# First stage stores transposed tiles in place of residuals; attention splits the loaded tiles and makes the residual from the input; VectorE interleaves groups

## The chip, the cores and the metric

The kernel runs on one core of one Trainium2 chip. The metric is the device time of one execution in microseconds, of which less is better; the time before is the median of three runs. Rows come from one profiled execution of the same kernel. A comparison of two kernels on the chip can tell about 0.2% of this time, some 4 us, from no change.

## The reference, cut to what matters

The inputs are 8192 tokens of 512 floats. Each is normalized; the result goes through windowed attention, which itself normalizes once more (root mean square) and adds its own input back, and through a mixture of 128 experts, two per token, with room for 128 tokens per expert. The sum with the input is the output.

```python
def reference(x, g, Wqkv, Wo, wg, we):
    xn = layernorm(x)
    # attention on xn: rms norm, 16 heads of 32, window of 128: keys (i, i + 128] of the previous and own block
    h = rms(xn) * g @ Wqkv -> q, k, v -> softmax(q k / sqrt(32), masked) v @ Wo
    attn = xn + h
    # experts on xn: logits xn @ wg, top two by softmax, position in the expert by order, dropped beyond 128
    y = g1 * yb[idx1] + g2 * yb[idx2]        # yb = buf (128 experts x 128 slots) @ we
    return x + attn + y                      # = (x + xn) + h + y
```

In the kernel, x + xn is written as x * rplus + nbias_x, with rplus = 1 + 1/sd and nbias_x = -mean/sd for each token. The doubly normalized row, which attention and the experts read, is xa = x * inv[1] + nbias.

## The kernel before, in words

There are three stages in one program, one after the other, and the instruction stream of each engine is written out by hand: the order in which instructions stand in an engine's function is the order in which that engine runs them, with waits on semaphores between engines. Nothing reorders them.

**First stage (norms and routing).** The 64 tiles of 128 tokens are worked in 16 groups of four (TB = 4); a loop body (`norm_body`) has two groups, h = 0 and 1. For each group VectorE takes bn_stats of four tiles (`spread`, L1038), aggregates, asks ScalarE for a root (`root_of`, L860, a logarithm and an exponential) and refines it to the factors (`factors`, L1051). ScalarE writes the normalized tiles xa (`norms`, L842), POOL writes the residual tiles x + xn into ysb (`norm_tiles`, L422), and SP stores both to memory (L311 and L313) and loads the x tile of two groups later behind them (L316). PE transposes xa (L603), ScalarE copies the transposed tile to xT1 (L873, two buffers), and PE makes the gate's logits (L612). One group later VectorE takes the best two experts of each token (`rank`, L1073: MAX8, indices, masks), PE counts positions (L632 to L637), VectorE reads them and makes one-hot rows (`place`, L1100), and PE adds to the table of token numbers (L646). ScalarE, between tiles, sums exponentials (`sums`, L893, after tile 1), makes `mask_id` (`put_ids`, L884, after tile 2) and, at the end of the group, runs root_of and keep_logits. VectorE's order in a body is rank of the previous group, spread of the group two ahead, place of the previous group, factors of the group two ahead; within each, a small operation waits for the one before it (`chain.settle`).

**Experts.** For 128 experts POOL gathers 128 rows of xa by index, PE transposes them and multiplies by the expert's matrix, and ScalarE copies and stores the result.

**Attention.** The 64 tiles are worked in 32 pairs; a body has two pairs, h = 0 and 1, and a pair has eight steps s. In every step PE makes scores of step s + 2 (L756), values of step s - 1 (L778), transposed probabilities of step s (L788), and then the units that the list SCHEDULE gives: "kq" (keys and queries of the next pair), "v" (values), "wo" (the output product) and "xT". The xT unit (steps 1 and 5) has PE transpose one tile of xa of two pairs later into a PSUM bank (L720); ScalarE rounds it to xT_hi (L959) and VectorE takes the rest as xT_lo (L1237), so that products can be made of three passes. VectorE merges scores (L1261 to L1268), inverts the sums (L1277), takes the split of the output (L1281), combines the expert rows into acc (`combine_first`, L1284; `combine_second`, L1291) and adds the output product (L1247). POOL scales the probabilities (L485), masks their transpose (L490), takes differences of values (L496) and gathers expert rows. SP loads xa (`load_xa3`, L345) and acc, from the stored residual (`load_acc`, L348), and stores acc. PROJECTION (L552) is the lead-in that fills pair 0 and part of pair 1.

```python
        SCHEDULE = [
            [("kq", 0, 0), ("kq", 0, 1)],
            [("xT", 0, 0), ("wo", 1, 0)],
            [("kq", 0, 2), ("kq", 0, 3)],
            [("kq", 1, 0), ("kq", 1, 1)],
            [("kq", 1, 2), ("kq", 1, 3)],
            [("xT", 1, 0), ("wo", 0, 0)],
            [("v", 0, 0)],
            [("v", 1, 0)],
        ]
```

## Time and profile before

| | |
|---|---|
| runs | 1976.56, 1975.64, 1973.45 us; median 1975.64 |
| profiled execution | 1971.1 us, of which the span 1969.4 |
| busy in the span | PE 1879.4 us (95%), VectorE 1229.6 (62%), POOL 1082.9 (55%), ScalarE 954.3 (48%) |
| moved by DMA | 340.60 MB, 173 GB/s over the span |
| first stage | to about 211 us |
| experts | about 211 to 722 us |
| attention | from 722 us to the end; a steady body takes 75.9 us |

PE is TensorE, PEld its weight loads, DVE is VectorE, ACT ScalarE, POOL GpSimd and SP SyncE. Times are microseconds from the start of the span; "mean ns" in a grouped row is the mean of one instruction, "x" the number of them, and in brackets stands how long the engine was idle just before and who released it. Busy shares over the whole span mix three stages with different limits and are read stage by stage.

### The profile page before, as it was taken

The page shows a single profiled execution, that of the slowest core. Times are in us where ns is not written, and L with a number is a line of the kernel's source. Part 1 is how long each engine was busy: PE and PEld are TensorE (multiplying, and loading weights), DVE is VectorE, ACT ScalarE, POOL GpSimd, SP SyncE. Part 2 cuts the span into 40 slices and gives each one's busy share as a digit, 9 for nine tenths or more (in the row PEclk, how much of TensorE's full clock was granted, in tenths as well). Part 3 has the DMA queues.
Part 4 walks back from the last instruction along what each step waited for, and adds up shares of the span by engine and source line. Part 5 has one row for each costly group of instructions (what it writes and reads, how often), then busy time and mean ns, then how long its engine had stood idle before and what let it go on. Part 6 is the DMA issues. An engine that isn't in the chain of part 4 may idle for free.

```text
span 1969.4 us, 45894 instructions
## 1 busy us (share of the span) xinstructions
PE 1879.4 (95%) x14628; PEld 1353.0 (69%) x14628; DVE 1229.6 (62%) x2452; ACT 954.3 (48%) x3135; POOL 1082.9 (55%) x1242
## 2 busy tenths in 40 slices
PE   5777799999999999999999999999999999999996
PEld 5666455554555567787777777778777777877774
DVE  6888333223111117777777777778777777778775
ACT  6777232111111115555555555565565655555554
POOL 4444333232223215766676676676766666666765
PEclk9999899999999999999999999999999999999998
DMA  9896599999999962122121221211222122121210
GB/s 336 307 324 233 176 405 407 395 405 391 406 404 403 402 260 60 60 66 79 65 69 59 85 69 53 91 59 64 70 74 69 59 85 69 54 90 57 66 59 34
DMA packets 113132, 340.60 MB, mean 173 GB/s; under 512 B 14016, under 2 KB 14016, under 8 KB 96576
## 3 DMA queue, kind: packets, MB, share of 16 engines
q1 hardware_dynamic: 74176, 239.37, 32.3%
q0 software_dynamic: 20480, 67.13, 10.6%
q10 hardware_dynamic: 18432, 33.56, 4.4%
q8 instruction: 22, 0.36, 0.1%
q14 instruction: 22, 0.18, 0.0%
HBM read 256.12 MB, written 83.89 MB: 173 GB/s over the span
## 4 chain that ended last, share of the span: by engine, by line
PE 35%; issue 28%; POOL 26%; DVE 7%; ACT 1%; POOLq 1%; DMA 1%; DVEq 0%; SPq 0%; ACTq 0%
PE score_ps L687 22%; POOL probs L485 14%; PE bank L708 6%; POOL rows L511 5%; POOL v_change L496 3%; PE score_ps L678 3%; POOL pT_prev L490 2%; DVE bn L1043 1%; PE score_ps L756 1%; PE bank L788 1%; PE bank L778 1%; DVE idx L1083 1%; DVE onehot L1110 1%; POOLq L39 1%; POOL slot_now L509 1%
## 5 line engine op out<-in xcount | busy, mean ns | idle before, releaser
L997 ACT ACTIVATE probs<-merged,nmx 128x128 f32<-128x128 f32 x1024 | 399.2, 391 | 169.2 <-DVE nmx L1268 165.9
L687 PE MATMUL score_ps<-wexp,xT 128*128 128x512 f32 x1024 | 462.8, 595 | 1.5 <-DVE xT L1168 1.5
L490 POOL TENSOR_TENSOR pT_prev<-pT_all,keep_prev 128x512 f32<-128x512 f32 x256 | 299.8, 1171 | 272.6 <-ACT pT_all L976 272.5
L485 POOL TENSOR_TENSOR probs<-probs,rsum 128x512 f32<-128x512 f32 x256 | 315.5, 1232 | 42.2 <-DVE rsum L1277 42.2
L1168 DVE COPY xT<-score_ps 128x512 f32<-128x512 f32 x128 | 88.5, 692 | 383.3 <-PE score_ps L678 383.1
L687 PEld LDWEIGHTS score_ps<-wexp,xT 128*128 128x128 f32 x1024 | 187.1, 193 | 187.2 <-issue 187.2
L708 PE MATMUL bank<-xT_hi,wqkv_hi 128*128 128x256 f32 x1024 | 300.6, 294 | 2.5 <-DVE xT_lo L1237 2.2
L976 ACT ACTIVATE pT_all<-bank 128x512 f32<-128x512 f32 x256 | 153.0, 598 | 301.2 <-PE bank L788 300.6
L708 PE MATMUL bank<-xT_hi,wqkv_lo 128*128 128x256 f32 x1024 | 289.6, 283 | 0.0
L708 PE MATMUL bank<-xT_lo,wqkv_hi 128*128 128x256 f32 x1024 | 289.3, 282 | 0.0
L924 ACT ACTIVATE ysb<-score_ps 128x512 f32<-128x512 f32 x128 | 76.3, 596 | 417.9 <-PE score_ps L687 417.9
L1261 DVE COPY merged<-score_ps 128x512 f32<-128x512 f32 x256 | 176.8, 690 | 84.4 <-PE score_ps L756 69.2
L708 PEld LDWEIGHTS bank<-xT_hi,wqkv_hi 128*128 128x128 f32 x1024 | 194.6, 190 | 2.9 <-DVE xT_lo L1237 2.3
L708 PEld LDWEIGHTS bank<-xT_lo,wqkv_hi 128*128 128x128 f32 x1024 | 194.6, 190 | 0.0
L708 PEld LDWEIGHTS bank<-xT_hi,wqkv_lo 128*128 128x128 f32 x1024 | 194.4, 190 | 0.0
L1266 DVE COPY_PREDICATED merged<-above,score_ps 128x512 f32<-128x512 int8 x256 | 190.7, 745 | 5.2
L997 ACT ACTIVATION_READ_ACCUMULATOR probs<-merged,nmx 128x1 f32 x1024 | 191.5, 187 | 0.0
L511 POOL DMA_INDIRECT rows<-yb_rows,slot_now x128 | 129.8, 1014 | 102.7 <-POOL slot_now L509 98.1
L756 PE MATMUL score_ps<-k_sb,q_sb 32*128 32x256 f32 x2048 | 183.7, 428 | 2.2 <-DVE merged L1266 1.6
L1268 DVE TENSOR_REDUCE nmx<-merged 128x4 f32<-128x512 f32 x256 | 175.7, 686 | 8.8
L471 POOL DMA_INDIRECT rows<-xa_rows,idx_now x128 | 124.6, 973 | 101.8 <-POOL idx_now L469 97.6
L788 PE MATMUL bank<-ident,probs 128*128 128x128 f32 x1024 | 168.8, 288 | 2.6 <-POOL probs L485 2.6
(160 smaller groups left out, 3229.7 us busy)
## 6 DMA issues: line engine op xcount, KB each, us to landing
wexp<-in_L_ffn_we SPq DMA_DIRECT2D x128, 1024.0 KB, 8.1
yb_rows<-ysb ACTq DMA_DIRECT2D x128, 256.0 KB, 7.9
x<-in_L_attn_x SPq DMA_DIRECT2D x64, 256.0 KB, 4.3
xpx_rows<-ysb SPq DMA_DIRECT2D x64, 256.0 KB, 3.4
xa<-xa_rows SPq DMA_DIRECT2D x32, 512.0 KB, 5.0
acc<-xpx_rows SPq DMA_DIRECT2D x64, 256.0 KB, 4.7
out<-acc SPq DMA_DIRECT2D x64, 256.0 KB, 2.2
xa_rows<-rows SPq DMA_DIRECT2D x32, 256.0 KB, 4.0
```

Source lines behind the costliest of these rows:

```text
L485: gp.tensor_tensor(part, part, rsum[:, s % 2, :].unsqueeze(2).to_broadcast([P, 4, P]), ALU.mult).then_inc(probs_scaled, 1)
L490: gp.tensor_tensor(pT_prev[:, s % 2, :], pT_all[:, s % 2, :], keep_prev[:, :], ALU.mult).then_inc(pT_made, 1)
L511: apart(gp.indirect_dma_start(y[:, a, :], None, yb_rows[:, :], bass.IndirectOffsetOnAxis(ap=slot_now[:, a, c:c + 1], axis=0))).then_inc(ar ...
L687: ins = mm(y_ps[b % 2][:, :], rowsT[:, b % 2, k, :], wexp[:, b, k, :], start=(k == 0), stop=(k == KT - 1))
L708: ins = mm(dst, a(k), b(k), start=(k == 0 and p == 0), stop=(k == KT - 1 and p == 2))
L756: ins = mm(score_ps[:, hh, 0:2 * P], q_sb[rows_h, h, grp, a * P:(a + 1) * P], k_sb[rows_h, grp, keys], start=True, stop=True, tile_positio ...
L788: ins = nc.tensor.transpose(pT_ps[:, hh * P:(hh + 1) * P], probs[:, s % 2, hh * P:(hh + 1) * P], ident[:, :])
L976: sc.activation(pT_all[:, s % 2, :], pT_ps[:, :], ACT.Copy).then_inc(pT_copied, 1)
L997: ins = sc.activation(probs[:, s % 2, hh * P:(hh + 1) * P], merged[:, s % 2, hh * P:(hh + 1) * P], ACT.Exp, bias=nmx[:, s % 2, hh:hh + 1], ...
L1261: chain.did(ve_.tensor_copy(now, cur_ps))
L1266: apart(ve_.copy_predicated(now, above[:, :, :], prev_ps)).then_inc(score_read, 1)
L1268: ve_.tensor_reduce(nmx[:, s % 2, :], now, AX.X, ALU.max, negate=True).then_inc(nmx_made, 1)
```

## The change

The first stage no longer makes or stores the residual. ScalarE copies the transposed tile into ysb (four buffers in place of two), from where PE makes the logits, and SP stores it to memory as xT_tiles, one group later in SP's order. rplus and nbias_x are kept for all tiles. Attention loads these transposed tiles; ScalarE rounds them straight from the loaded tile (`round_xT`), VectorE subtracts from the loaded tile (`take_off_xT`), and PE's xT units are gone, which leaves 12 units per pair. acc is loaded from the input, and ScalarE turns it into the residual in place (`residual`), which VectorE's first combination waits for. In the first stage VectorE's operations of two groups are interleaved, the factors have two buffers, ScalarE's sums and root_of both stand after tile 2 and put_ids after the tiles, and PE counts positions after tile 3 instead of tile 2. POOL keeps only count_group there.

```diff
-    xpx_rows = nc.dram_tensor("xpx_rows", [T, D], F32, kind="Internal")
+    xT_tiles = nc.dram_tensor("xT_tiles", [T, D], F32, kind="Internal")
...
-        rowsT, xa1, xp1 = xT1, (rows, xa_odd), ysb
+        rowsT, xa1 = xT1, (rows, xa_odd)
+        xTa = [ysb[:, j, :].rearrange("p (k c) -> p k c", k=KT) for j in range(TB)]
...
+            def store_xT(n, j):
+                wait(sp, xT_made, n + 1)
+                sp.dma_start(xT_tiles[bass.ds(n * P, P), :], ysb[:, j, :]).then_inc(xT_out[j], 16)
+
             def norm_body(i):
                 for h in range(2):
                     for j in range(TB):
                         n = (i * 2 + h) * TB + j
+                        if not (is_first(i) and h == 0):
+                            store_xT(n - TB, j)
                         wait(sp, xa_made, n + 1)
                         sp.dma_start(xa_rows[bass.ds(n * P, P), :], xa1[h][:, j, :]).then_inc(xa_out[h][j], 16)
-                        wait(sp, xpx_made, n + 1)
-                        sp.dma_start(xpx_rows[bass.ds(n * P, P), :], xp1[:, j, :]).then_inc(xpx_out[j], 16)
...
-                sp.dma_start(acc[:, slot, :], xpx_rows[bass.ds(n * P, P), :]).then_inc(acc_in[slot], 16)
+                sp.dma_start(acc[:, slot, :], x_rows[bass.ds(n * P, P), :]).then_inc(acc_in[slot], 16)
...
-                    wait(sp, xT_tr, pair * 2 + 2)
-                    load_xa3(pair + 2, h)
+                    wait(sp, xT_split, pair * 2 + 2)
+                    load_xT3(pair + 2, h)
...
-            def norm_tiles(i, h):
...
-            [("xT", 0, 0), ("wo", 1, 0)],
+            [("wo", 1, 0)],
...
-            [("xT", 1, 0), ("wo", 0, 0)],
+            [("wo", 0, 0)],
...
-                        if j == 2 and not (is_first(i) and h == 0):
+                        if j == 3 and not (is_first(i) and h == 0):
                             positions(*group_back(i, h))
...
-                if kind == "xT":
-                    if a == 0:
-                        wait(pe, xa3_in[h], (body_of[0] + 2) * 16)
-                    for k in range(KT):
-                        ins = nc.tensor.transpose(dst[:, k * P:(k + 1) * P], strided(xa3[:, h, a, :], k), ident[:, :])
-                    ins.then_inc(xT_tr, 1)
...
-                    wait(act, logits_done, n - 1)
-                    sc.activation(xT1[:, j % 2, :, :], t_ps[j % 2][:, :], ACT.Copy).then_inc(xT_made, 1)
+                    wait(act, logits_done, n + 1 - TB)
+                    wait(act, xT_out[j], g * 16)
+                    sc.activation(xTa[j], t_ps[j % 2][:, :], ACT.Copy).then_inc(xT_made, 1)
                     if not (is_last(i, NG) and h == 1):
                         norms(i, h + 1, j)
-                    if j == 1 and not (is_first(i) and h == 0):
-                        sums(*group_back(i, h))
-                    if j == 2 and not (is_first(i) and h == 0):
-                        put_ids(*group_back(i, h))
-                if not is_last(i, NG):
-                    root_of(g + 2)
+                    if j == 2:
+                        if not (is_first(i) and h == 0):
+                            sums(*group_back(i, h))
+                        if not is_last(i, NG):
+                            root_of(g + 2, h)
+                if not (is_first(i) and h == 0):
+                    put_ids(*group_back(i, h))
                 keep_logits(g, h)
...
+            def round_xT(a, pair, k):
+
+                h = h_now[0]
+                wait(act, xT3_in[h], k * 16 + 16)
+                wait(act, v_done, pair * 2 - 2)
+                sc.activation(xT_hi[:, h, :, a * P:(a + 1) * P], xT3[:, h, a, :], ACT.Copy).then_inc(xT_hi_made, 1)
+
+            def residual(n, slot, k):
+
+                wait(act, acc_in[slot], k * 16 + 16)
+                sc.activation(acc[:, slot, :], acc[:, slot, :], ACT.Identity, bias=nbias_x[:, bass.ds(n, 1)],
+                              scale=rplus[:, bass.ds(n, 1)]).then_inc(resid_made, 1)
...
                         copy_pT(i, h, s)
...
+                        if s in (1, 5) and not is_last(i, NB):
+                            round_xT(s // 4, pair + 2, i + 1)
                         if not (is_last(i, NB) and h == 1 and s >= 6):
                             exps(i, h, s + 2)
                         for uu, unit in units:
-                            if unit[0] != "xT" and unit_exists(unit, i, h):
+                            if unit_exists(unit, i, h):
                                 read_unit(unit, uu, pair)
+                        if s == 2:
+                            residual(pair * 2 + 1, 2 * h + 1, i)
+                        if s == 6 and not (is_last(i, NB) and h == 1):
+                            residual(pair * 2 + 2, (2 * h + 2) % 4, i + h)
...
             def norm_body(i):
                 for h in range(2):
                     g = i * 2 + h
-                    if not (is_first(i) and h == 0):
-                        rank(*group_back(i, h))
-                    if not is_last(i, NG):
-                        chain = Chain(dve, stat_step, (g + 2) * STATS)
-                        spread(i + 1, h, chain)
-                    if not (is_first(i) and h == 0):
-                        place(*group_back(i, h))
-                    if not is_last(i, NG):
-                        factors(g + 2, chain)
...
+                        best_two(bi, bh, route)
+                    if ahead:
+                        statistics(i + 1, h, 0, stats)
+                        statistics(i + 1, h, 1, stats)
+                    if ranked:
+                        best_experts(bh, route)
+                    if ahead:
+                        statistics(i + 1, h, 2, stats)
+                        statistics(i + 1, h, 3, stats)
+                    if ranked:
+                        choices(bi, bh, route)
+                    if ahead:
+                        aggregates(h, stats)
+                        variances(h, stats)
+                    if ranked:
+                        masks(bi, bh, route)
+                    if ahead:
+                        refine_square(g + 2, h, stats)
+                        refine_product(h, stats)
+                        refine_root(h, stats)
+                        factors(g + 2, h, stats)
+                    if ranked:
+                        own_positions(bi, bh)
+                        place(bi, bh, 0)
+                        place(bi, bh, 1)
...
+            def take_off_xT(a, pair):
+                h = h_now[0]
+                wait(dve, xT_hi_made, pair * 2 + a + 1)
+                cols = slice(a * P, (a + 1) * P)
+                ve_.tensor_tensor(xT_lo[:, h, :, cols], xT3[:, h, a, :].rearrange("p (k c) -> p k c", k=KT),
+                                  xT_hi[:, h, :, cols].bitcast(F32), ALU.subtract).then_inc(xT_split, 1)
...
-                wait(dve, acc_in[slot], i * 16 + 16)
+                wait(dve, resid_made, n + 1)
...
+                        if s in (1, 5) and not is_last(i, NB):
+                            take_off_xT(s // 4, pair + 2)
```

The small functions named in VectorE's new order (`statistics`, `aggregates`, `variances`, the three `refine` steps, `best_two`, `best_experts`, `choices`, `masks`, `own_positions`) are the lines of spread, factors, rank and place cut into pieces, with the same operations. The lead-in of attention rounds and subtracts pair 0 before its first products, and pair 1 and the first residual after its last value product.

## Rows read from the trace of the kernel before

**Rows 1.** Busy time by stretch: us, then PE, PEld, DVE, ACT, POOL, granted clock, DMA, GB/s.

```profile
25.45:62.70 37.25, 29.08 (x192) 24.63 (x191) 31.96 (x118) 28.40 (x70) 17.92 (x22) 0.86 1.04 398
62.70:110.78 48.08, 35.75 (x277) 31.35 (x276) 41.78 (x156) 37.95 (x94) 21.37 (x28) 1.00 0.86 293
...
1000.00:1200.00 200.00, 200.00 (x1972) 157.58 (x1972) 152.39 (x251) 115.98 (x429) 138.85 (x143) 1.00 0.22 70
```

**Rows 2.** Waits in 800 to 1900 us: who waited for whom, us in total, times, longest.

```profile
ACT pT_all L976 <- PE bank L788: 267.1, 173, 2.3
...
PE bank L788 <- POOL probs L485: 0.3, 1, 0.3
```

**Rows 3.** Busy time by stretch: an attention step with an xT unit, one without.

```profile
1057.89:1062.96 5.07, 5.07 (x46) 3.75 (x45) 3.89 (x7) 3.49 (x15) 3.58 (x6) 1.00 0.19 52
...
1081.97:1086.56 4.59, 4.59 (x42) 3.26 (x41) 4.05 (x6) 1.95 (x8) 3.01 (x3) 1.00 0.50 137
```

**Rows 4.** Timeline of DVE and POOL in attention; the last row is from the first body.

```profile
1061.51 0.68 DVE L1237 TENSOR_TENSOR xT_lo<-bank,xT_hi 128x512 fp32r<-128x512 f32 x1
...
1052.23 0.74 DVE L1296 SCALAR_TENSOR_TENSOR acc<-rows,w,acc 128x512 f32<-128x512 f32 x1
...
1065.96 1.31 DVE L1289 SCALAR_TENSOR_TENSOR acc<-rows,w,acc 128x512 f32<-128x512 f32 x1
...
1061.61 1.03 POOL L485 TENSOR_TENSOR probs<-probs,rsum 128x512 f32<-128x512 f32 x1
...
1066.67 1.50 POOL L485 TENSOR_TENSOR probs<-probs,rsum 128x512 f32<-128x512 f32 x1
...
761.94 3.75 DVE L1289 SCALAR_TENSOR_TENSOR acc<-rows,w,acc 128x512 f32<-128x512 f32 x1
```

**Rows 5.** ACT: its timeline late in a pair; its norms, grouped, of the first stage.

```profile
1088.47 0.60 ACT L976 ACTIVATE pT_all<-bank 128x512 f32<-128x512 f32 x1 [1.13 <-PE bank L788]
...
L851 ACT ACTIVATE xa_odd<-x,nbias,inv 128x512 f32<-128x512 f32 x24 | 19.3, 806 | 3.9 <-DVE nbias_x L1065 3.3 <-DVE nbias L1063 0.6
```

**Rows 6.** Timeline of PE in attention's first body.

```profile
748.76 0.75 PE L720 MATMUL bank<-ident,xa 128*128 128x128 f32 x4 [1.76 <-ACT v_sb L969]
```

**Rows 7.** Timeline of DVE and ACT in the first stage, one group's steps.

```profile
102.94 2.48 DVE L1043 BATCH_NORM_STATS2 bn<-x 128x6 f32<-128x512 f32 x4
...
106.12 1.29 DVE L1106 TENSOR_REDUCE own_all<-bank 128x512 f32 x2
107.33 1.28 DVE L1110 TENSOR_TENSOR onehot<-iota_own,own_all 128x512 fp32r<-128x512 f32 x2
108.90 0.17 DVE L1056 SCALAR_TENSOR_TENSOR tmp<-inv 128x8 f32<-128x8 f32 x1 [0.29 <-DVE onehot L1110]
...
110.78 0.88 DVE L1080 MAX8 top<-logit_now 128x8 f32<-128x128 f32 x4 [0.60 <-DVE ir L1068]
...
112.83 0.14 DVE L1084 SCALAR_TENSOR_TENSOR nmax<-top,ir 128x4 f32 x1
...
101.41 0.49 ACT L900 ACTIVATE junk_z<-logit_now,nmax,ir 128x128 f32<-128x128 f32 x1 [1.45 <-DVE nmax L1084]
...
103.33 0.58 ACT L873 ACTIVATE xT<-score_ps 128x512 f32<-128x512 f32 x1
...
107.29 0.20 ACT L862 ACTIVATE log_ve<-ve 128x8 f32<-128x8 f32 x1
107.52 0.21 ACT L864 ACTIVATE inv<-log_ve 128x8 f32<-128x8 f32 x1
```

**Rows 8.** Timeline of DVE: MAX8 of group 14.

```profile
192.94 0.87 DVE L1080 MAX8 top<-logit_now 128x8 f32<-128x128 f32 x4 [2.19 <-ACT logit_now L858]
```

**Rows 9.** DMA issues: x in 25 to 62 and 62 to 110 us; residuals, whole page.

```profile
x<-in_L_attn_x SPq DMA_DIRECT2D x13, 256.0 KB, 7.0
...
x<-in_L_attn_x SPq DMA_DIRECT2D x16, 256.0 KB, 3.2
...
xpx_rows<-ysb SPq DMA_DIRECT2D x64, 256.0 KB, 3.4
```

More of the change, by code:

```diff
@@ L196, in telephone_moe @@
         v_change = sb("v_change", [P, 2, D])
[L197 removed]
+        xT3 = sb("xT3", [P, 2, 2, D])
         acc = sb("acc", [P, 4, D])
@@ L331, in _ @@
             norm_body(NG - 1)
+            for j in range(TB):
+                store_xT(NT - TB + j, j)
             def expert_loads(i):
@@ L569, in unit_index @@
             kind, a, c = unit
-            if kind == "xT":
-                return pair * 2 + 4 + a
             if kind == "v":
@@ L582, in unit_consumed @@
                 return (kq_even, kq_odd)[c % 2], pair * 4 + 4 + 2 * a + c // 2 + 1
-            return {"xT": xT_split, "v": v_made, "wo": fin_done}[kind], unit_index(unit, pair) + 1
+            return {"v": v_made, "wo": fin_done}[kind], unit_index(unit, pair) + 1
         def key_cols(h):
@@ L801, in run_units @@
                     held[u % 2] = unit_consumed(unit, pair)
-            body_of[0] = -1
-            for u, (unit, pair) in enumerate(PROJECTION):
+            for u, unit in enumerate(PROJECTION):
                 if u == FIRST_V:
@@ L811, in _ @@
                     scores(0, 0, 1)
-                run_units([(u, unit)], pair, pair % 2, -1)
+                run_units([(u, unit)], -1, 1, -1)
             def body(i):
-                body_of[0] = i
                 if not is_first(i):
-                    for u in (12, 13):
+                    for u in (10, 11):
                         held[u % 2] = unit_consumed(UNITS[u], i * 2 - 1)
@@ L1000, in exps @@
                 ins.then_inc(probs_made, 1)
-            for u, (unit, pair) in enumerate(PROJECTION):
-                h_now[0] = pair % 2
+            for a in range(2):
+                round_xT(a, 0, 0)
+            h_now[0] = 1
+            for u, unit in enumerate(PROJECTION):
                 if u in (FIRST_V, FIRST_V + 1):
                     exps(0, 0, u - FIRST_V)
-                read_unit(unit, u, pair)
+                read_unit(unit, u, -1)
+            for a in range(2):
+                round_xT(a, 1, 0)
+            residual(0, 0, 0)
             def body(i):
@@ L1019, in body @@
                         u += len(SCHEDULE[s])
-                        for uu, unit in units:
-                            if unit[0] == "xT" and unit_exists(unit, i, h):
-                                read_unit(unit, uu, pair)
+                        if s in (1, 5) and not is_last(i, NB):
+                            round_xT(s // 4, pair + 2, i + 1)
                         if not (is_last(i, NB) and h == 1 and s >= 6):
@@ L1036, in _, with statistics, aggregates @@
             STATS, ROUTE = 14, 6
-            def spread(i, h, chain):
-                i, h = group_in_body(i, h)
-                for j in range(TB):
-                    wait(dve, x_in[h][j], i * 16 + 16)
-                    chain.did(ve_.bn_stats(bn6[:, j, :], x1[:, h, j, :]))
+            def statistics(i, h, j, chain):
+                wait(dve, x_in[h][j], i * 16 + 16)
+                chain.did(ve_.bn_stats(bn6[:, j, :], x1[:, h, j, :]))
+            def aggregates(h, chain):
                 chain.settle()
@@ L1070, in factors, with best_two @@
                 chain.settle()
+                chain.did(ve_.tensor_tensor(ir2[:, bass.ds(g * TB, TB)], tmp8[:, 0, :], inv[:, h, 0, :], ALU.mult))
                 assert chain.n == STATS, chain.n
-            def rank(i, h):
-                g = i * 2 + h
-                now = bass.ds(g * TB, TB)
-                chain = Chain(dve, route_step, g * ROUTE)
-                wait(dve, logits_kept, g + 1)
+            def best_two(i, h, chain):
+                wait(dve, logits_kept, i * 2 + h + 1)
@@ L1087, in rank, with masks @@
                 chain.did(ve_.tensor_copy(l12_all[:, :, now], top8[:, :, 0:2].rearrange("p j c -> p c j")))
+                assert chain.n == ROUTE, chain.n
+            def masks(i, h, chain):
+                g = i * 2 + h
+                now = bass.ds(g * TB, TB)
                 chain.settle()
@@ L1136, in _ @@
-            rank(NG - 1, 1)
-            place(NG - 1, 1)
+                    ranked = not (is_first(i) and h == 0)
+                    ahead = not is_last(i, NG)
+                    stats = Chain(dve, stat_step, (g + 2) * STATS)
+                    if ranked:
+                        bi, bh = group_back(i, h)
+                        route = Chain(dve, route_step, (bi * 2 + bh) * ROUTE)
+                        best_two(bi, bh, route)
+                    if ahead:
+                        statistics(i + 1, h, 0, stats)
+                        statistics(i + 1, h, 1, stats)
@@ L1298, in _ @@
             chain = Chain(dve, merge_step, 0)
-            for u, (unit, pair) in enumerate(PROJECTION):
-                h_now[0] = pair % 2
+            for a in range(2):
+                take_off_xT(a, 0)
+            h_now[0] = 1
+            for u, unit in enumerate(PROJECTION):
                 if u == FIRST_V:
@@ L1304, in _ @@
                     merge(0, 0, 1, chain, lambda: invert_sums(0, 0, 0))
-                read_unit(unit, u, pair)
+                read_unit(unit, u, -1)
+            for a in range(2):
+                take_off_xT(a, 1)
             FIRST = chain.n
```

164 lines of the change are left out of this document (78 added, 86 removed).

## The prediction

> **What bounds the kernel now.** I read the busy time by stretch first, because the kernel is three kernels in a row. In the first stage (to about 211 us) VectorE is the fullest engine: from 62.70 to 110.78 us, four groups of four tiles, it is busy 41.78 of 48.08 us, 10.45 of 12.02 per group; ScalarE is busy 9.5, and DMA moves 293 GB/s. Earlier, while expert weights come in as well, three groups take 37.25 us at 398 GB/s [rows 1]. The experts issue nothing that is edited; their stretch moves as a block. In attention PE shows no idle time in 200 us, at a granted clock of 1.00, the upper of its two levels (2.4 GHz), while VectorE, the next, is busy 152 [rows 1].
>
> A busy PE is not yet the bound, so the waits come next. Between 800 and 1900 us the large waits all end on PE: ScalarE waits 267.1 us for PE's transposes of the probabilities. The other way PE waits 0.3 us for POOL's scaled probabilities, once [rows 2]. The chain that ended last runs much through POOL and "issue", but a chain follows releasers back even where nobody stood waiting; the waits decide: PE sets the pace. What the change is worth there is read from steps. One with an xT unit and an output product takes 5.07 us; one whose only unit is a value product of the same twelve 512-column matmuls takes 4.59 [rows 3].
>
> **Attention: the transposes leave PE.** Four xT units per body go from fifteen of the sixteen bodies (the last has none): 60, and 4 more from the lead-in. In the fourteen steady bodies that is 56 x 0.48 = 26.9 us, if no other engine has become the limit at 4.59 us. Steps without an xT unit already run at 4.59, so each engine need only carry what is new:
> - VectorE's subtraction keeps its place but reads two SBUF tiles, no longer PSUM and SBUF. Before, it took 0.68 us. The nearest row of two large SBUF inputs is the combination with the expert rows: 0.74 when POOL is just ending one, 1.31 when it begins early in a POOL operation, and POOL's next one then takes 1.50 where 1.03 is usual [rows 4]. I take 1.31, since its place beside POOL is the same. In the tightest step VectorE is busy 3.89 of 5.07 us [rows 3]; with 0.63 more it is 4.52 of 4.59: full, but not over. POOL is busy 3.58 there; 0.47 more makes 4.05.
> - ScalarE rounds from SBUF rather than from PSUM, at the same place, some 0.03 us dearer at most, and covered. It gains a residual, once per tile, after its unit of the third and seventh step. Its nearest row is the norm, the same form: 0.81 us. Ahead of the next copy ScalarE idles 1.13 us in the seventh step [rows 5]. Covered at nothing; without that cover the copy to pT would be late by 0.8 and PE's values next. The new wait for the residual stands before VectorE's first combination, but the residual is made four steps earlier.
> - DMA: acc comes from the input and xT3 from the tiles, as many bytes as before. SP's wait for the split instead of the transpose is met a pair early. Nothing.
> - The lead-in keeps its first link: PE's two transposes fall away, but ScalarE must round after its last expert copy, and VectorE subtracts after that. Later PE's second transpose waited 1.76 us for the value copy [rows 6]; the next key products need not. But VectorE's two subtractions of pair 1 still stand behind ScalarE's value copy, ahead of the next merge. With the first body's four units (4 x 0.48) I take 2 us off; bounds 4 off and 1 on.
>
> **First stage: VectorE's order.** A group's work is the same; waits between dependent small operations are filled with another group's. POOL loses its residuals, with which VectorE's small operations collided. Were every gap filled, the period would be VectorE's 10.45 of busy time. What I expect to be late next is a new loop: ScalarE's logarithm and exponential now stand behind the four sums in tile 2, and the sums wait for nmax. From the rows of one group [rows 7]: the start of MAX8 to the end of nmax 2.19 (110.78 to 112.97); four bn_stats now between them 2.48; hand-over 0.29 (what tmp waits for onehot); four sums 1.92 (101.41 to 103.33); Ln and Exp 0.44; hand-over 0.29; refinement and factors 1.28 (108.90 to 110.18); positions and one-hots, now last, 2.49 (106.12 to 108.61). Sum 11.38 us, against (37.25 + 48.08)/7 = 12.19 [rows 1]: 0.81 x 13 full groups = 10.5 us. Its bounds are 0 and (12.19 - 10.45) x 13 = 22.6. The last two groups have no statistics, and ScalarE's logits were late for them, by 2.19 us in group 14 [rows 8]; with the identifiers put after the tiles I take 1.2 off each, 2.4.
>
> The queues. SP gives up 64 residual stores and gets 64 tile stores, one group later, behind its wait for xT; at the start four stores no longer stand between the x loads of the third group, 4 x 256 KB at 398 GB/s = 2.6 us; I take 2. Against this, statistics move ahead of their old place, so the last x of a group has less lead. It is issued after the group's fourth norm; ahead of the fourth bn_stats are then 2.05 us of VectorE to the last index and 1.9 of three bn_stats [rows 7], and ScalarE's identifiers and logits less hand-overs, put at 1.5 (an estimate): 5.4 us. It lands in 3.2, but in 7.0 while weights come in [rows 9]. Two such groups at 1.6 cost 3 us. POOL has only its counting left. ScalarE's wait for the tile store is a whole group long: nothing.
>
> **Sum.** 26.9 + 2 + 10.5 + 2.4 + 2 - 3 = 40.8 us off the profiled execution's 1971.1 (span 1969.4): 1930.3. That run lies 4.5 below the median of the runs, 1975.64, so the forecast of the median is 1935.
>
> **Rivals.**
> A. The first stage gives nothing: x arrives late in every group. For it: 7.0 us to land where DMA is at 398 GB/s [rows 1, 9], and a faster group asks for more. Against it: outside the weights 3.2 us is shorter than the lead. Then 1975.6 - 28.9 = 1946.7.
> B. Attention gives half: at 4.59 VectorE is full in the tightest step and POOL's scaling is delayed by 0.47. For it: [rows 3, 4]; against: only one step in eight is so tight. 13.5 less: 1948.5.
> C. The loop through the sums is hidden and the first stage falls to VectorE's busy time: 22.6 in place of 10.5, no late x: 1920. Against: ScalarE's sums cannot start before nmax.
> D. Slower: the subtraction starves. One combination in the first body took 3.75 us, across three POOL operations [rows 4]. If every subtraction did, VectorE would get 3.07 us more in a step with 0.70 spare (4.59 - 3.89), and the merge would be 2.37 late. ScalarE's idle, 1.13 in a step [rows 5], covers some of it; 1.24 per unit is left, 60 x 1.24 = 74 us, against 40.8 gained: 2009. It decides above 0.68 per unit, that is from a subtraction of 3.2 us on. Against: the other rows of this kind are 0.74 and 1.31.
> The Trainium skill, SBUF — State Buffer, "Who interferes with whom", says that VectorE with two SBUF inputs and a reading GpSimd exclude each other and that whoever issues first keeps the port for the whole instruction. By that rule the wait is at most one POOL operation, the subtraction at most about 1.9 us, and D could not happen, the sum staying as it is; the row of 3.75 us does not fit it, so the trace keeps D alive.
> E. No change, because the steps are paced by something that no wait shows (the chain's "issue"): 1975.
>
> **Numbers.** Forecast 0.56, A 0.17, B 0.10, C 0.10, D 0.04, E 0.03. The forecast's own range is 1927 to 1943, from the lead-in's bounds and some 5 us either way in the first stage. To hold 8 in 10 I take in A and B, leave out C, D and E (0.17): 1922 to 1951. About 0.2% (4 us) is what a measurement can tell from no change: faster 0.93, same 0.03, slower 0.04.
>
> **What would show it.** Right: no transposes of xa in attention, steps with an output product at 4.6 us, PE still waiting for nobody, the subtraction near 1.3 us, 11.4 us between the MAX8s of the first stage, the experts unchanged. Wrong: PE waiting for POOL's probabilities or for score_read; xT_lo above 2 us; VectorE waiting for x; refinement waiting long for the exponential.

## The result and the profile after

The changed kernel takes 1952.78 us (median of 6 runs, 1951.05 to 1954.48), the kernel before 1974.55 in the same series (6 runs): ratio 0.9886 [0.987, 0.9902]. It is faster, by 21.8 us where 40 were forecast, and the time lies above the range. The profiled executions differ by 19.0 (spans 1969.4 and 1950.4), and the marks of the traces divide these as follows. Marks are the starts of VectorE's MAX8 in the first stage, the first transposes of the experts, the first key product and the score products of attention.

| stretch (us, before and after) | forecast | measured |
|---|---|---|
| start to the first MAX8: 25.45, 23.55 | -2 | -1.9 |
| 13 distances between MAX8s: to 183.12, 186.38 | -10.5 + 3 | +5.2 |
| last two groups: to 201.71, 202.96 | -2.4 | -2.0 |
| to the first expert transposes: 216.46, 218.52 | 0 | +0.8 |
| experts, to the first key product: 725.43, 726.16 | 0 | -1.3 |
| lead-in and first body, to 816.30, 815.81 | -2 | -1.2 |
| fourteen steady bodies, to 1879.66, 1859.62 | -26.9 | -19.6 |
| last body and end | 0 | +1.0 |
| sum | -40.8 | -19.0 |

Two lines hold the miss: 12.7 us in the distances of the first stage, 7.3 in the steady bodies.

Busy time by stretch, changed kernel (columns as in [rows 1], whose stretches these are):

```profile
25.45:62.70 37.25, 25.37 (x178) 22.42 (x180) 30.68 (x111) 27.07 (x68) 7.53 (x9) 0.91 0.99 356
62.70:110.78 48.08, 35.28 (x257) 31.48 (x262) 44.19 (x157) 36.83 (x91) 10.04 (x12) 0.93 0.85 303
1000.00:1200.00 200.00, 200.00 (x1970) 155.86 (x1970) 162.06 (x257) 127.14 (x451) 146.31 (x143) 1.00 0.23 74
```

In the second row VectorE (third number of busy time) shows 44.19 of 48.08 us where it had 41.78. Little is left of its gaps, yet the distance between MAX8s is 12.11 us: its work has become longer. One group on VectorE, timeline of the changed kernel:

```profile
150.06 0.86 DVE L1080 MAX8 top<-logit_now 128x8 f32<-128x128 f32 x4
...
154.25 0.14 DVE L1091 SCALAR_TENSOR_TENSOR nmax<-top,ir 128x4 f32 x1
...
155.23 1.29 DVE L1106 TENSOR_TENSOR mask<-iota_row,e_all 128x512 bf16<-128x512 f32 x2
157.04 0.74 DVE L1054 SCALAR_TENSOR_TENSOR tmp<-inv 128x8 f32<-128x8 f32 x1 [0.51 <-ACT inv L841]
157.81 0.17 DVE L1058 TENSOR_TENSOR tmp<-tmp,ve 128x8 f32<-128x8 f32 x1
158.02 0.53 DVE L1062 SCALAR_TENSOR_TENSOR inv<-tmp,inv 128x8 f32<-128x8 f32 x1
158.58 0.16 DVE L1068 SCALAR_TENSOR_TENSOR nbias<-mv,inv 128x4 f32<-128x4 f32 x1
158.71 0.60 DVE L1069 TENSOR_SCALAR rplus<-inv 128x4 f32 x1
...
159.76 1.29 DVE L1115 TENSOR_REDUCE own_all<-bank 128x512 f32 x2
160.96 1.28 DVE L1123 TENSOR_TENSOR onehot<-iota_own,own_all 128x512 fp32r<-128x512 f32 x2
162.16 0.28 DVE L1080 MAX8 top<-logit_now 128x8 f32<-128x128 f32 x1
```

POOL in the same group, its counting of the masks:

```profile
156.60 1.15 POOL L433 TENSOR_TENSOR pairs_sum<-mask 128x512 bf16<-128x512 bf16 x1 [9.44 <-DVE mask L1106]
157.84 0.68 POOL L435 TENSOR_TENSOR group_sum<-pairs_sum 128x256 bf16<-128x256 bf16 x1
158.60 0.68 POOL L438 TENSOR_TENSOR before<-before,group_sum 128x256 bf16<-128x256 bf16 x1
```

The operations tmp (first step of the refinement), inv (its last) and rplus (a factor) took about 0.17 us before (tmp in [rows 7]; inv 0.17 and rplus 0.16 in the same group). Here each starts inside a POOL operation and ends 0.03 us after it: tmp at 157.78 (POOL 157.75), inv at 158.55 (158.52), rplus at 159.31 (159.28). The ones that start in POOL's gaps (157.81, 158.58) keep their 0.17. From tmp to own_all it is 2.72 us (2.68 to the end of ir, as the forecast's 1.28 was counted); the forecast's other terms came out 0.7 smaller in all, which leaves the period 0.73 above it.

The other half of the forecast's loop is there as forecast: ScalarE's four sums begin when nmax is made, logarithm and exponential follow them, and VectorE's tmp waits 0.51 us for that (timeline of ScalarE, changed kernel):

```profile
154.56 0.49 ACT L879 ACTIVATE junk_z<-logit_now,nmax,ir 128x128 f32<-128x128 f32 x1 [1.05 <-DVE nmax L1091]
...
156.48 0.19 ACT L839 ACTIVATE log_ve<-ve 128x8 f32<-128x8 f32 x1
156.71 0.21 ACT L841 ACTIVATE inv<-log_ve 128x8 f32<-128x8 f32 x1
```

In attention PE still waits for almost nobody (waits of 800 to 1900 us, as [rows 2]):

```profile
ACT pT_all L965 <- PE bank L767: 212.0, 163, 1.8
...
PE bank L757 <- POOL pT_prev L482: 1.3, 1, 1.3
PE bank L767 <- POOL probs L477: 0.3, 1, 0.3
```

Yet a steady body fell from 75.9 to 74.29 us, 1.62, not by 4 x 0.48 = 1.92. The steps show where: an output step went from 5.07 to 4.605, but three of the four steps with key products went from 4.65 to 4.68. The lines below are the start of each step on PE, that is, its score products. Before, the second begins after an output step, the others after steps with key products:

```profile
1057.89 0.71 PE L756 MATMUL score_ps<-k_sb,q_sb 32*128 32x256 f32 x8
1062.96 0.71 PE L756 MATMUL score_ps<-k_sb,q_sb 32*128 32x256 f32 x8
1067.61 0.71 PE L756 MATMUL score_ps<-k_sb,q_sb 32*128 32x256 f32 x8
1072.25 0.71 PE L756 MATMUL score_ps<-k_sb,q_sb 32*128 32x256 f32 x8
```

The same in the changed kernel:

```profile
1015.44 0.71 PE L735 MATMUL score_ps<-k_sb,q_sb 32*128 32x256 f32 x8
1020.04 0.71 PE L735 MATMUL score_ps<-k_sb,q_sb 32*128 32x256 f32 x8
1024.72 0.71 PE L735 MATMUL score_ps<-k_sb,q_sb 32*128 32x256 f32 x8
1029.40 0.71 PE L735 MATMUL score_ps<-k_sb,q_sb 32*128 32x256 f32 x8
```

### The profile page after: what moved, and what is told of

Its sections match the earlier page's. It is cut to its first block, busy times and chain, and to the rows that moved or that the text cites. A ratio compares the mean times of both kernels' runs of the same rounds, so it can differ in the third digit from the quotient of the medians.

```text
span 1950.4 us, 45343 instructions
## 1 busy us (share of the span) xinstructions
PE 1852.8 (95%) x14357; PEld 1326.0 (68%) x14372; DVE 1260.7 (65%) x2452; ACT 999.8 (51%) x3199; POOL 1059.4 (54%) x1178
## 4 chain that ended last, share of the span: by engine, by line
PE 35%; POOL 28%; issue 26%; DVE 5%; ACT 2%; DMA 1%; POOLq 1%; SPq 0%; DVEq 0%; ACTq 0%
PE score_ps L674 22%; POOL probs L477 15%; PE bank L695 6%; POOL rows L503 6%; POOL v_change L488 3%; PE score_ps L665 3%; POOL pT_prev L482 3%; PE bank L767 1%; DMA x<-in_L_attn_x 1%; PE score_ps L735 1%; PE bank L757 1%; ACT junk_z L879 1%; DVE bn L1037 1%; POOLq L39 1%; POOL slot_now L501 1%
## 5 line engine op out<-in xcount | busy, mean ns | idle before, releaser
L477 POOL TENSOR_TENSOR probs<-probs,rsum 128x512 f32<-128x512 f32 x256 | 341.0, 1332 | 40.7 <-DVE rsum L1325 40.7
```

The costliest lines, as they stand in the source:

```text
L477: gp.tensor_tensor(part, part, rsum[:, s % 2, :].unsqueeze(2).to_broadcast([P, 4, P]), ALU.mult).then_inc(probs_scaled, 1)
```

## The experiments

Periods are the distance between MAX8s in groups without weights; "transposes" is the start of the first expert transposes (218.52 in the changed kernel). Edits are against the changed kernel. e1 to e10 were run once each, so they are compared by distances inside their traces rather than by their whole times.

**POOL counts later (e1).**

```
-                wait(pool, mask_made, k * 2 + 2)
+                wait(pool, placed, k * 2 + 2)
```

> Edit: POOL's counting of a group waits for the group's one-hots instead of its masks; all else as in the changed kernel. Theory T1 (VectorE's small factor operations are stretched by POOL's three counting operations, which start with the masks): refinement and factors fall from 2.68 us to about 1.3, the period of the first stage from 12.11 to 10.7 to 11.4, the first expert transposes come at 201 to 209 instead of 218.5. Rival R1 (the stage is paced by x arriving, or by ScalarE's loop of tiles): the period stays at 12.0 or more and VectorE shows a wait of over 1 us per group on x or on the logits. Rival R2 (the collision only moves): the period stays at 11.8 to 12.2, with MAX8, bn_stats or one-hots longer than in the changed kernel.

Measured: period 10.79 to 10.89 us, transposes 214.78, span 1946.6. The first line below is tmp over the middle of the stage in the changed kernel, the second the same in e1 (count, shortest, median and longest in ns):

```profile
L1054 DVE SCALAR_TENSOR_TENSOR tmp<-inv x10: 655/702/748, 71.0 to 181.2; 128x8 f32<-128x8 f32 x10
```

```profile
L1054 DVE SCALAR_TENSOR_TENSOR tmp<-inv x11: 166/167/169, 60.0 to 173.0; 128x8 f32<-128x8 f32 x11
```

T1 stands: 1.28 us of the period were POOL's counting, and it costs nothing beside MAX8 and bn_stats, where it now lies. But the transposes came only 3.7 us earlier, not 9 to 18: the 13 distances took 10.4 us less although two of them were 15.07 and 15.09, while the start was 0.8 later and the last two groups with the end of the stage took 5.9 more (both below).

**Logarithm ahead of the sums (e2).** In the third tile of ScalarE the two calls change places.

```
-                        if not (is_first(i) and h == 0):
-                            sums(*group_back(i, h))
                         if not is_last(i, NG):
                             root_of(g + 2, h)
+                        if not (is_first(i) and h == 0):
+                            sums(*group_back(i, h))
```

> Edit: in the third tile ScalarE makes logarithm and exponential ahead of the four sums, not behind them. My forecast's loop (sums, then logarithm, then refinement) would make the period 12.11 minus the wait of 0.5 us ahead of the refinement, 11.6. T1 (POOL's counting holds up the refinement anyway): the wait goes, the refinement takes as much longer, period 11.9 to 12.1. R1 (x or ScalarE's tiles): 12.1 unchanged.

Measured: period 11.57 to 11.59, transposes 215.76. The forecast's loop is right, and my T1 was too wide: the held-up refinement starts 0.5 us earlier and ends as much earlier. POOL's first count now catches its second operation, tmp<-tmp,ve, which takes 1.15 us and again ends 0.03 us after POOL's.

**Both (e5).**

> Edit: both edits of e1 and e2 together (counting after the one-hots, logarithm and exponential ahead of the sums). Each alone shortened the period, from 12.11 to 10.83 and to 11.58. If the two costs stand one behind the other on VectorE (theory): the period falls to 10.2 to 10.5, VectorE's own busy time, outside the two stretches in which weights come in. Rival (after e1 the sums no longer hold it, the next limit is ScalarE or x): 10.7 to 10.9 as in e1. In the two stretches with weights the gaps stay at 13 to 15 us if late x makes them, so the first expert transposes come at 209 to 213.

Measured: period 10.89 to 11.03, span 1944.9. That is next to the rival: once counting is moved, the sums are no longer the limit. VectorE then waits 0.63 to 0.74 us for ScalarE's logits ahead of MAX8.

**VectorE's old order (e3).** Only the order of the calls in VectorE's loop is as before the change:

```
                         best_experts(bh, route)
                         choices(bi, bh, route)
                         masks(bi, bh, route)
...
                         own_positions(bi, bh)
                         place(bi, bh, 0)
                         place(bi, bh, 1)
                     if ahead:
                         refine_square(g + 2, h, stats)
```

> Edit: VectorE's order in the first stage as it was before the change (ranking, statistics, positions and one-hots, refinement and factors, one group after the other); stores, buffers and attention as in the changed kernel. T1: the refinement, now last, runs when POOL has finished counting, so it takes about 1.3 us, but the waits between dependent operations are back: period 11.5 to 12.2, the interleaving is worth nothing. Rival (the interleaving gained its 0.8 us and something else, such as late x, took it): the old order is slower, 12.7 to 13.0. Rival (interleaving costs by itself): under 11.4.

Measured: period 11.16 to 11.40, transposes 207.41, 1941.79 us, 11 below the changed kernel's median. The mean of nine, 11.26, lies below T1's 11.5. This is the second rival: interleaved as the change has it, the order costs something by itself, with all else of the change in place. Timelines of VectorE and then of POOL in e3:

```profile
143.88 2.46 DVE L1037 BATCH_NORM_STATS2 bn<-x 128x6 f32<-128x512 f32 x4
...
149.46 0.16 DVE L1054 SCALAR_TENSOR_TENSOR tmp<-inv 128x8 f32<-128x8 f32 x1
```

```profile
144.05 1.15 POOL L433 TENSOR_TENSOR pairs_sum<-mask 128x512 bf16<-128x512 bf16 x1 [8.52 <-DVE mask L1106]
```

In this order POOL counts beside the four bn_stats (2.46 us; 2.48 in [rows 7]), and the refinement comes when it is done. The interleaving moved the refinement into the one stretch in which POOL works.

**Weights behind the last x (e8), and one megabyte at a time (e10).** VectorE's waits of the changed kernel while weights come in (timeline, two MAX8s and the statistics between them):

```profile
36.08 0.86 DVE L1080 MAX8 top<-logit_now 128x8 f32<-128x128 f32 x4
37.53 0.69 DVE L1037 BATCH_NORM_STATS2 bn<-x 128x6 f32<-128x512 f32 x1 [0.58 <-DMA x<-in_L_attn_x]
39.41 0.69 DVE L1037 BATCH_NORM_STATS2 bn<-x 128x6 f32<-128x512 f32 x1 [1.19 <-DMA x<-in_L_attn_x]
41.31 0.70 DVE L1037 BATCH_NORM_STATS2 bn<-x 128x6 f32<-128x512 f32 x1 [0.16 <-DMA x<-in_L_attn_x]
43.27 0.69 DVE L1037 BATCH_NORM_STATS2 bn<-x 128x6 f32<-128x512 f32 x1 [1.26 <-DMA x<-in_L_attn_x]
...
51.78 0.48 DVE L1080 MAX8 top<-logit_now 128x8 f32<-128x128 f32 x2
```

They add up to 3.19 us, and this distance is 15.70 where others are 12.11. The edit of e10 on SP, behind the last x load of a group (e8 issues all of it together behind the last x of the stage):

```
+                    g = i * 2 + h
+                    if 3 <= g < 7:
+                        load_expert(g - 3, g - 3)
+                    elif 7 <= g < 7 + KT:
+                        c = g - 7
+                        sp.dma_start(raw_qkv[:, c, :], ...).then_inc(raw_in, 16)
+                    elif g == 7 + KT:
+                        sp.dma_start(raw_wo[:, :, :], ...).then_inc(raw_wo_in, 16)
```

> Edit: SP issues the loads of the first four experts' weights and of the two attention weights (8 MB in all) only behind the last x load of the first stage, instead of among the x loads at the third to fifth and at the eighth and fourteenth group. Theory X (VectorE's statistics, now ahead of the ranking, wait for x while weights come in): the long distances between MAX8s, 12.53, 15.70 and 13.50 us, become 12.1 to 12.3, the first expert transposes come at 212 to 214.5 instead of 218.5. Rival (those distances have another cause, such as the stores of tiles or the start): they stay, 217 to 219. A cost may show at the seam: the last stores and the first expert's weights compete with 8 MB, 0 to 5 us later there.

Measured: every distance 12.10 to 12.41, but 21.42 at the seam (the step to the last group but one), span 1961.6. There the tile stores stand behind 8 MB, and ScalarE waits for one of them, much dearer than the 0 to 5 us I allowed (waits of 181 to 203 us in e8):

```profile
ACT ysb L847 <- DMA xT_tiles<-ysb: 11.5, 1, 11.5
```

> Edit: SP issues the weights one megabyte or less at a time, one load behind the last x load of each of the fourth to twelfth group (four experts, then the attention weights in four parts, then the output weights); nothing else. With all of them behind the last x the distances between MAX8s were 12.11 throughout, but the last groups waited 21.4 us for stores queued behind 8 MB. Theory X (x was late only because several megabytes stood ahead of it): every distance 12.1 to 12.6, the seam as in the changed kernel (7.96 and 8.62), the first expert transposes at 212 to 215 instead of 218.5, span 1944 to 1947. Rival (any megabyte ahead of x makes it late): nine distances of 12.8 to 14.5, first transposes at 220 or later.

Measured: 12.10 to 12.12 after a first 12.76, seam 7.96 and 8.61, transposes 213.11, span 1945.1. Theory X holds for two distances: 5.0 us (3.59 + 1.39) went, where several megabytes had stood ahead of x. The first, 0.42 above the rest in the changed kernel, did not go: VectorE waits there 0.67 us for x, 0.91 in e10 and 0.55 in e8 (12.41), so the weights are not its cause.

**The lead-in (e4, e9).** In the changed kernel PE waits for the second pair's subtraction and then runs at a granted clock of 0.50, the lower level, for 5.4 us; in e4, which makes it at once, PE waits for POOL instead (timelines of PE, changed kernel and e4):

```profile
749.90 0.55 PE L695 MATMUL bank<-xT_hi,wqkv_hi 128*128 128x256 f32 x1 [2.94 <-DVE xT_lo L1294]
```

```profile
753.54 0.43 PE L757 MATMUL bank<-pT_all,v_sb 128*32 128x128 f32 x8 [1.26 <-POOL pT_prev L482]
...
757.62 0.66 PE L757 MATMUL bank<-pT_all,v_sb 128*32 128x128 f32 x8 [1.79 <-POOL pT_prev L482]
```

```
             h_now[0] = 1
+            for a in range(2):
+                round_xT(a, 1, 0)
```

(and take_off_xT likewise on VectorE; both leave their place behind the loop)

> Edit: in the lead-in of attention the second pair's rounding and subtraction follow the first pair's at once, instead of standing behind the first values. Theory L (the changed lead-in waits 2.94 us for this subtraction and then runs one step of key products at the lower clock, 5.4 us instead of 2.85): the long step of 9.64 us falls to 5 to 6.5, attention takes 3 to 5 us less than 1227.4. Rival (POOL, whose first gathers delay the first masked probabilities to 752, takes the place of the wait): 0 to 1 us less. First stage unchanged at a period of 12.1.

Measured: the long step fell to 4.07 us, but a later one grew to 7.96; from the first key product to the end of that row of steps 87.74 us, against 89.65: 1.9 less, between theory and rival. The wait was real, and part of its price went over to POOL: from the first score products on it is 73.98 us against 77.42, 3.4 less. Ahead of them it is 1.5 more, 13.76 against 12.23, at a granted clock of 0.88 and not 1.00, of which more under e9.

> Edit: lead-in of attention alone. Rounding and subtraction of the second pair stand behind the seventh and eighth unit (the last key products of the lead-in) instead of behind the first values; POOL issues the two gathers of the first tile ahead of its first scaling. From the first key product to the 16th following score step the changed kernel takes 89.65 us (726.16 to 815.81), with the split at the very start 87.74, and there POOL's gathers took the place of the wait (1.26 and 1.79 us, and one more step at the lower clock). Theory: with both out of the way no wait over 1 us is left and the clock stays up, 82 to 85. Rival (the chain merge, exponential, scaling, transposes is too long for steps of 3.6 us anyway): 86 to 88.

Measured: 87.65, in the rival's range. The parts say more: from the first score step on it is 72.65 us against 77.42, but from the first key product to that step 15.00 against 12.23, at a mean granted clock of 0.80 and not 1.00. So 4.8 us were won and 2.8 lost against this one profile. The two windows up to the first score step, changed kernel and e9:

```profile
726.16:738.39 12.23, 11.62 (x96) 11.45 (x97) 1.70 (x4) 1.54 (x4) 0.00 (x0) 1.00 0.30 87
```

```profile
726.75:741.75 15.00, 14.27 (x97) 14.10 (x97) 2.45 (x6) 2.58 (x6) 2.14 (x3) 0.80 0.31 106
```

The loss is not shown to be the edit's. A wait of 3.15 us stands ahead of the first key product in both, and with this lead-in unedited the same stretch took 13.53 to 14.97 us in e1, e2, e3, e5, e8 and e10 (granted clock 0.80 to 0.89): the changed kernel's 12.23 is the exception. From the first score step on, these six took 74.8 to 77.4, so the edit won 2.2 to 4.8 us there.

**Transposes put back (e6).**

```
+                    for k in range(KT):
+                        nc.tensor.transpose(dst[:, k * P:(k + 1) * P], ident[:, :], ident[:, :])
                     split_product(dst[:, :], lambda k: oT_hi[:, k, :], ...
```

> Edit: ahead of each output product of attention PE makes four 128x128 transposes of the identity into the bank that the product then overwrites; nothing else (32 pairs of units, two per body half). This measures what a transpose unit costs PE with nothing else of it in the way. In the changed kernel a half body takes 37.14 us: output steps 4.605, steps with key products 4.68, value steps 4.605; before, 37.95: 5.07, 4.65 (one of them 4.685), 4.58 and 4.605. Theory P (a unit costs 0.465 us, but some 0.1 us per half body is lost again since the steps that follow a transpose are 0.03 shorter): output steps 5.07, key steps 4.65, a body 75.9. Rival (the 0.03 come from the changed tiles or from VectorE's two SBUF inputs): output steps 5.07, key steps 4.68, a body 76.15. First stage as in the changed kernel.

Measured: a body takes 75.72 us. The steps of e6, with an output step first:

```profile
984.15 0.71 PE L737 MATMUL score_ps<-k_sb,q_sb 32*128 32x256 f32 x8
989.18 0.71 PE L737 MATMUL score_ps<-k_sb,q_sb 32*128 32x256 f32 x8
993.82 0.71 PE L737 MATMUL score_ps<-k_sb,q_sb 32*128 32x256 f32 x8
998.47 0.71 PE L737 MATMUL score_ps<-k_sb,q_sb 32*128 32x256 f32 x8
```

5.03, then 4.64 and 4.65: theory P. With four transposes nobody reads, output steps grow by 0.42 and the key steps behind them shrink to 4.65, as they were before the change. So taking a transpose unit out is worth less than its own step shows: 0.405 us in the change (1.62 / 4), where the output step fell by 0.465.

**Put together (e11, e12, e13).** e11 joins e1, e10 and e9; e12 joins e3, e10 and e9.

> Edit: counting after the one-hots (e1), weights spread (e10), and the lead-in of e9, together. Theory: the three causes add up. The period is 10.8 to 11.0 in all full groups, the long distances of e1 (15.07, 15.09) are gone; first expert transposes at 202 to 206; lead-in 3 to 5 us shorter; span 1928 to 1936 against 1946.6 in e1. Rival (with 10.8 us per group DMA is too full for a megabyte more: some 290 GB/s plus 95): distances of 11.5 to 13 in the groups with weights, span 1938 to 1943.

> Edit: VectorE's old order (e3), weights spread (e10), and the lead-in of e9. e3 had a period of 11.27, two long distances (13.29, 12.78) and span 1940.0. Theory (the interleaved order is worth 0.4 us per group once POOL's counting is out of its way, and no more): the period stays 11.2 to 11.4, span 1931 to 1938, 2 to 7 us above e11. Rival (the two orders are worth the same, x and ScalarE set the pace in both): within 1.5 us of e11.

Measured in 5 runs each: 1934.22 us (1933.04 to 1935.12; ratio to the kernel before 0.9795 [0.9769, 0.982]) and 1933.79 (1933.17 to 1935.00; 0.9794 [0.9769, 0.982]): equal, as the rival had it, though the periods are 10.78 to 10.90 (after a first of 11.89; one distance of 11.47) and 11.16 to 11.39 (after a first of 10.72; one of 11.60). What the shorter period won, e11 lost at the end of the stage: from the last MAX8 to the transposes 20.34 us, against 15.59. Timeline of PE in e11, at that end:

```profile
187.26 0.58 PE L615 MATMUL bank<-mask,tri_own 128*128 128x512 bf16 x1 [2.93 <-POOL before L434]
...
195.11 0.29 PE L649 MATMUL bank<-before,ones 128*128 128x128 bf16 x1 [4.70 <-POOL before L434]
```

The late count, harmless in the loop, stands on the path where no next group covers it. e13 therefore counts the last three groups behind their masks again:

```
-                wait(pool, placed, k * 2 + 2)
+                last_three = isinstance(i, int) and i * 2 + h >= NG * 2 - 3
+                wait(pool, mask_made if last_three else placed, k * 2 + 2)
```

> Edit: as e11, but POOL counts the last three groups, beside which no statistics or refinement runs any more, right behind their masks. In e11 the end of the first stage took 20.34 us from the last MAX8 to the first expert transposes, with PE waiting 2.93 and 4.70 us for POOL's last counts; in e12 it took 15.59. Theory: the end shrinks to 15.5 to 16, the first expert transposes come at 198.5 to 200, the median is 4 to 5 us below e11's 1934.22, 1929 to 1930.5, and below e12's 1933.79. Rival (the first expert's rows or weights arrive no earlier, as they share DMA with the last stores): 1932 to 1934.

Measured: transposes 199.14, end 15.84, median 1929.75 us (5 runs, 1928.76 to 1931.66), ratio to the kernel before 0.9774 [0.9759, 0.9788]. This version beats both kernels, by 43.6 us (1973.30 in that series) and by 23 us (1952.78, in the first series). It is also 4.0 below e12, in another series whose kernel before lay 0.5 higher: about that much is the interleaved order with late counting worth over the old order with counting behind the masks. The old order with late counting was not run.

## Why the prediction was wrong, step by step

- **The failed step** is the term "refinement and factors 1.28" of the first stage's loop. It was taken from a place in the trace where POOL was idle, and used at a place where POOL's counting has just been started by the masks. The refinement with its factors measured 2.68 us there; with counting elsewhere the tmp in it is back at 0.167 and the period at 10.83 (e1). The prediction said "POOL has only its counting left" and priced that at nothing. It was the wrong way round: in the old order counting lay beside bn_stats, and the interleaving brought it onto the small operations. Period 12.11 instead of 11.38: 9.5 us over 13 groups.
- **The rule that was cited** bore on this very place, and I weighed it only against the subtraction. The Trainium skill, SBUF — State Buffer, "Who interferes with whom", says that of a VectorE operation with two SBUF inputs, or one in a two-port mode, and a reading GpSimd operation the one issued first keeps the shared port for the whole instruction. The rows above agree with that: the three late starters end 0.03 us after POOL's operation each time. Two of them, tmp and inv, have two inputs in SBUF; in which mode rplus ran, with its one, no run shows.
- **The loop through the sums** was right in kind and size: e2 took it away and the period fell by 0.53 us; VectorE had shown a wait of 0.51 there. Rival C, the fall to VectorE's busy time, was out of reach: the next limit is ScalarE's logits at 10.9 us (e5).
- **Late x** was forecast at 3 us and cost 5.4: 5.0 in the two distances with weights (e10), and 0.4 in the first, where the weights play no part. Rival A had it in every group; it was in three. The remaining 0.8 us of the 12.7 is the period before, 12.13 over these 13 distances where I had 12.19 from two stretches.
- **The start** (2 us; 1.9) and **the last two groups** (2.4; 2.0) came as forecast. For the start that is partly luck: in the other runs, none of which edits the start, the first MAX8 came at 23.15 to 24.62, that is 0.8 to 2.3 us earlier than before.
- **Attention, 26.9 us:** a mis-sized term, as output steps are faster by 0.465 us but, in each half body, three key steps slower by 0.03 and one value step by 0.02, 0.405 per unit net: 4.2 us less (e6 shows the same with transposes that nobody reads).
- **Two late gathers, the other 3.1 us of attention.** Both kernels hold two gathers that start 3.45 and 1.23 us late with no visible releaser near the end of attention. Before, the step of the first took 5.28 us (0.67 more than its like) and the second cost nothing. Now they cost a step of 7.93 and one of 5.15. In the 7.93 PE waits 1.27 and 0.35 us for POOL and then runs for 3.1 us at a granted clock of 0.50; in e1 the same step, with the same waits but a clock of 1.00, takes 6.36. Ahead of the 5.15 a combination on VectorE took 3.95 us across three POOL operations, rival D's row once more. That the changed kernel has less slack for late gathers (POOL is busy 146.31 of 200 us, before 138.85) is likely, but no run isolates it. The first gather on POOL and the first product behind it on PE, changed kernel:

```profile
1786.23 1.17 POOL L503 DMA_INDIRECT rows<-yb_rows,slot_now  x1 [3.45 <-issue]
```

```profile
1788.64 0.43 PE L757 MATMUL bank<-pT_all,v_sb 128*32 128x128 f32 x8 [1.27 <-POOL pT_prev L482]
```

- **Subtraction and residual** were priced right. The subtraction takes a median of 1245 ns (forecast 1.31 us), the residual 802 ns (0.81), and POOL's scaling is often the longer one, 1485 against 1046; PE waits for none of it. Rivals B and D fall: no subtraction in 800 to 1900 us exceeds 1.248 us.

```profile
L1294 DVE TENSOR_TENSOR xT_lo<-xT,xT_hi x57: 679/1245/1248, 814.3 to 1858.1; 128x512 fp32r<-128x512 f32 x57
```

- **The lead-in** gave 1.2 of 2 us, inside its bounds, but by luck. Up to the first score products it took 1.5 us less than before, at a granted clock of 1.00 where it had been 0.88, and that stretch was longer, 13.53 to 14.97, in the six other runs named under e9, whose lead-in is the same. From there on it took 77.42 us against 77.11 before, although four transpose units were gone: PE's wait for the second pair, named in the prediction, stayed, 2.94 us where 1.76 had been [rows 6], with 5.4 us at 0.50 behind it. The kernel before, up to its first score products:

```profile
725.43:739.19 13.76, 13.15 (x96) 12.97 (x97) 1.70 (x4) 1.54 (x4) 0.00 (x0) 0.88 0.17 62
```

The range ended at rival A's time plus little. The result, 1952.78, is a first stage that gave nothing together with an attention that gave 7 us less; the range took in the first and not the two together.

## What to carry to other kernels

A duration holds for the neighbours it was read with: when work is interleaved to fill gaps, look at what the other engines do in the stretch it is moved to, and ask which of them is started by the very operation ahead of it. Moving the helper's work beside operations that it does not disturb was worth more here (1.28 us per group, e1) than the interleaving itself (0.4, e11 against e12). And price the end of a loop apart from its period: a delay that the next group covers stands open in the last one.

## What was not expected of the hardware

A transpose unit of 0.42 to 0.465 us on PE makes the steps behind it shorter, about 0.03 us each for some three steps, though PE shows no gap and a granted clock of 1.00 either way, and though nobody reads the transposes (e6). It is not theirs alone: behind the step of 7.93 us the next two took 4.65 and 4.58, where their like take 4.68 and 4.61. Why, these runs don't show. Operations of 0.17 us on 128x8 elements took up to 0.75 us (1.15 in e2) when they began inside a POOL operation, also rplus on 128x4, which has one tensor input (0.60 us); bn_stats and MAX8 beside the same POOL operations did not change (e1). Loads of 8 MB issued together held the last stores back so far that a distance of 8 us became 21.4 (e8); the same bytes, a megabyte per group, cost nothing that shows (e10).
